# A two-layer graph network on one core: half of the bias on VectorE, and the source sort's values by one wide predicated copy

## The diff under test

The bias stays a matmul in the first half of a block; in the second half VectorE adds it to the residual rows, from a tile that holds it on all partitions, and the products start the PSUM bank. In the source sort, ScalarE writes the values with each pair exchanged into a second tile (and brings the values from PSUM after a turn), and VectorE replaces them by one predicated copy over all 512 columns, the mask read twice. VectorE now waits in each step for its own minimum before the maximum, and for the predicated copy before the next comparison. The exchanges of a block stand in ScalarE's program behind the next block's evictions.

```diff
-def network(nc, dve, done, asked, turned, K, V, m, dv, psgn, pstep, bank_k, bank_v):
+def network(nc, dve, done, settled, other_ready, asked, turned, K, V, other, m, psgn, pstep, bank_k):
...
+        turn_next = i + 1 < len(steps) and steps[i + 1][0] == "turn"
         if what == "stage":
-            pair = [t[:, :].rearrange("p (b h k) -> p b h k", h=2, k=k) for t in (K[cur], V, K[1 - cur])]
+            pair = [in_pairs(t[:, :], k) for t in (K[cur], K[1 - cur])]
             ka, kb = pair[0][:, :, 0, :], pair[0][:, :, 1, :]
-            va, vb = pair[1][:, :, 0, :], pair[1][:, :, 1, :]
             mm = m[:, i % 2, :].rearrange("p (b k) -> p b k", k=k)
-            kept = dv[:, :].rearrange("p (b k) -> p b k", k=k)
             dve.wait_ge(done, keys)
-            v.tensor_tensor(mm, ka, kb, ALU.is_gt)
-            dve.wait_ge(done, values)
-            ready = result(v.tensor_copy(kept, va))
+            after(dve, settled, moves)
+            compared = result(v.tensor_tensor(mm, ka, kb, ALU.is_gt))
+            lower = result(v.tensor_tensor(pair[1][:, :, 0, :], ka, kb, ALU.min))
             yield i
-            v.tensor_tensor(pair[2][:, :, 0, :], ka, kb, ALU.min)
-            dve.wait_ge(done, ready)
-            moved = result(v.copy_predicated(va, mm, vb))
+            dve.wait_ge(done, lower)
+            keys = result(v.tensor_tensor(pair[1][:, :, 1, :], ka, kb, ALU.max))
             yield i
-            keys = result(v.tensor_tensor(pair[2][:, :, 1, :], ka, kb, ALU.max))
-            dve.wait_ge(done, moved)
-            last = v.copy_predicated(vb, mm, kept)
+            stage += 1
+            dve.wait_ge(done, compared)
+            dve.wait_ge(other_ready, stage)
+            swaps = m[:, i % 2, :].rearrange("p (b h k) -> p b h k", h=1, k=k).to_broadcast([P, FREE // (2 * k), 2, k])
+            last = v.copy_predicated(in_pairs(V[:, :], k), swaps, in_pairs(other[:, :], k))
+            last.then_inc(asked if turn_next else settled, 1)
+            asks += turn_next
+            moves += not turn_next
             cur = 1 - cur
...
+            if what == "turn":
+                dve.wait_ge(turned, asks)
+                cur = stages_to_turn(steps[i + 1:]) % 2
+                last = v.tensor_copy(K[cur][:, :], bank_k[:, :])
...
+def exchanged(nc, act, settled, other_ready, turned, V, other, bank_v):
...
+        from_bank = i > 0 and steps[i - 1][0] == "turn"
+        if from_bank:
+            act.wait_ge(turned, turns)
+        else:
+            after(act, settled, moves)
+        of = bank_v if from_bank else V
+        made = nc.scalar.activation(in_pairs(other[:, :], k), in_pairs(of[:, :], k)[:, :, ::-1, :], mybir.ActivationFunctionType.Copy)
+        if from_bank:
+            made = nc.scalar.activation(V[:, :], bank_v[:, :], mybir.ActivationFunctionType.Copy)
+        made.then_inc(other_ready, 1)
+        moves += steps[i + 1][0] != "turn" if i + 1 < len(steps) else 1
+        yield
...
-                v.tensor_tensor(bias_row[:, :, :], bias_bc[0:1, 1:2, :].to_broadcast([1, 4, D]), bias_bc[0:1, 2:3, :].to_broadcast([1, 4, D]),
+                v.tensor_tensor(bias4[:, :, :], bias_bc[:, 1:2, :].to_broadcast([P, 4, D]), bias_bc[:, 2:3, :].to_broadcast([P, 4, D]),
                                 ALU.add).then_inc(bias_ready, 1)
+                dve.wait_ge(bias_ready, 1)
                 for b in range(NB):
                     j, s = b // RING, b % RING
                     after(dve, stored[s], 16 * j)
                     dve.wait_ge(res_loaded[s], 16 * (j + 1))
                     for k in range(2):
+                        if k == 1:
+                            v.tensor_tensor(rin[s][:, 4:8, :], rin[s][:, 4:8, :], bias4[:, :, :], ALU.add).then_inc(half_biased, 1)
+                            dve.wait_ge(half_biased, b + 1)
                         dve.wait_ge(prod[s], 2 * j + k + 1)
                         v.tensor_tensor(yo[s][:, k * 4:k * 4 + 4, :], ps[4 + 2 * (s % 2) + k][:, :].rearrange("p (r d) -> p r d", r=4),
                                         rin[s][:, k * 4:k * 4 + 4, :], ALU.add).then_inc(y_ready[s], 1)
...
-                pipeline(act, NB, (0, copy_T), (2, store))
+                def exchange(j, s, b):
+                    for _ in range(moved[b]):
+                        next(order[2])
+                unrolled(NB, (0, copy_T), (1, exchange), (2, store))
...
                     for k in range(2):
                         bank = ps[4 + 2 * (s % 2) + k]
-                        nc.tensor.matmul(bank[:, :], ones[0:1, :], bias_row[:, :, :].rearrange("o r d -> o (r d)"), start=True, stop=False)
+                        if k == 0:
+                            nc.tensor.matmul(bank[:, :], ones[0:1, :], bias4[0:1, :, :].rearrange("o r d -> o (r d)"), start=True, stop=False)
                         pe.wait_ge(hidT_ready[s], 2 * j + k + 1)
                         for r in range(4):
-                            mm = nc.tensor.matmul(bank[:, r * D:(r + 1) * D], hidT[s % 2][:, k * 4 + r, :], root, start=False, stop=r == 3)
+                            mm = nc.tensor.matmul(bank[:, r * D:(r + 1) * D], hidT[s % 2][:, k * 4 + r, :], root, start=k == 1, stop=k == 1 or r == 3)
                         mm.then_inc(prod[s], 1)
```

More of the change, by code:

```diff
@@ L240, in network @@
     steps = list(sort_steps())
-    asks, cur, results = 0, FIRST, [0]
+    asks, moves, cur, results, stage = 0, 0, FIRST, [0], 0
     def result(ins):
@@ L249, in network @@
     kk = K[cur][:, :].rearrange("p (b h k) -> p b h k", h=2, k=2)
-    keys = values = result(v.tensor_scalar(kk[:, :, 1, :], kk[:, :, 1, :], -1.0, None, ALU.mult))
+    keys = result(v.tensor_scalar(kk[:, :, 1, :], kk[:, :, 1, :], -1.0, None, ALU.mult))
     for i, (what, k) in enumerate(steps):
+        turn_next = i + 1 < len(steps) and steps[i + 1][0] == "turn"
         if what == "stage":
-            pair = [t[:, :].rearrange("p (b h k) -> p b h k", h=2, k=k) for t in (K[cur], V, K[1 - cur])]
+            pair = [in_pairs(t[:, :], k) for t in (K[cur], K[1 - cur])]
@@ L269, in network @@
-            last = v.copy_predicated(vb, mm, kept)
-            cur = 1 - cur
[L271 to L287, removed]
-        else:
-            dve.wait_ge(done, keys)
-            last = v.tensor_scalar(K[cur][:, :], K[cur][:, :], pstep[:, k - 9:k - 8], None, ALU.mult)
@@ L291, in network @@
[L291 to L295, removed]
-        else:
-            keys = values = result(last)
-        yield i + 1
-    dve.wait_ge(done, values)
+            stage += 1
+            dve.wait_ge(done, compared)
+            dve.wait_ge(other_ready, stage)
+            swaps = m[:, i % 2, :].rearrange("p (b h k) -> p b h k", h=1, k=k).to_broadcast([P, FREE // (2 * k), 2, k])
@@ new lines, in network @@
+            last = v.copy_predicated(in_pairs(V[:, :], k), swaps, in_pairs(other[:, :], k))
+            last.then_inc(asked if turn_next else settled, 1)
+            asks += turn_next
+            moves += not turn_next
+            cur = 1 - cur
+        else:
+            if what == "turn":
+                dve.wait_ge(turned, asks)
+                cur = stages_to_turn(steps[i + 1:]) % 2
+                last = v.tensor_copy(K[cur][:, :], bank_k[:, :])
+            elif k < 8:
+                q = 1 << k
+                kk = K[cur][:, :].rearrange("p (b k) -> p b k", k=4 * q)
+                dve.wait_ge(done, keys)
+                last = v.tensor_scalar(kk[:, :, q:3 * q], kk[:, :, q:3 * q], -1.0, None, ALU.mult)
+            elif k == 8:
+                kk = K[cur][:, :].rearrange("p (b h k) -> p b h k", h=2, k=256)
+                dve.wait_ge(done, keys)
+                keys = result(v.tensor_scalar(kk[:, :, 1, :], kk[:, :, 1, :], -1.0, None, ALU.mult))
+                yield i
+                dve.wait_ge(done, keys)
+                last = v.tensor_scalar(K[cur][:, :], K[cur][:, :], psgn[:, 0:1], None, ALU.mult)
+            else:
+                dve.wait_ge(done, keys)
+                last = v.tensor_scalar(K[cur][:, :], K[cur][:, :], pstep[:, k - 9:k - 8], None, ALU.mult)
+            if turn_next:
+                asks += 1
+                last.then_inc(asked, 1)
+            else:
+                keys = result(last)
@@ new lines, in network, with in_pairs @@
+        yield i + 1
+    dve.wait_ge(done, keys)
+    dve.wait_ge(settled, moves)
+def in_pairs(t, k):
+    return t.rearrange("p (b h k) -> p b h k", h=2, k=k)
+def exchanged(nc, act, settled, other_ready, turned, V, other, bank_v):
+    steps = list(sort_steps())
+    turns, moves = 0, 0
+    for i, (what, k) in enumerate(steps):
+        if what == "turn":
+            turns += 1
+        if what != "stage":
+            continue
+        from_bank = i > 0 and steps[i - 1][0] == "turn"
+        if from_bank:
+            act.wait_ge(turned, turns)
+        else:
+            after(act, settled, moves)
[6 more added lines that the diff above has]
+        yield
@@ L757, in order_schedule @@
```

(21 more changed lines are left out.)

## The program it belongs to

```python
h = relu(layernorm(x))
# first layer: two rounds of
#   agg[n] = sum over types of the mean over edges of that type into n of (h @ W[type])[src]
#   h      = agg + h @ root + bias          (relu after the first round)
x = x + h
h = relu(layernorm(x)) @ weight             # second layer, 4 heads
alpha = softmax over the edges that share src of leaky_relu(e_src[src] + e_dst[dst])
x = x + segment_sum(alpha * h[dst], src) + bias_gat
```

## Baseline

| quantity | before |
|---|---|
| median of 3 runs | 4663.81 us |
| lowest and highest | 4644.65 and 4675.44 us |
| profiled execution, its own time | 4641.19 us |
| span of its profile | 4639.4 us |
| busy PE, DVE, ACT, POOL over the whole span | 66%, 57%, 35%, 68% |
| DVE's first and last addition of a residual in the stage (L1137) | start at 1604.6 and 2205.3 us |

### Profiler output for the unedited kernel

How to read it: one execution, slowest core, us unless ns; L and a number is a source line. 1 busy time by engine, 2 the same in 40 slices (tenths; PEclk the granted TensorE clock), 3 DMA queues, 4 the chain that set the end, 5 groups by cost and what they waited for, 6 DMA issues and landing times. The chain is left out here.

```text
span 4639.4 us, 66136 instructions
## 1 busy us (share of the span) xinstructions
PE 3082.0 (66%) x15675; PEld 2481.2 (53%) x15675; DVE 2648.6 (57%) x8849; ACT 1634.1 (35%) x3704; POOL 3159.8 (68%) x2785
## 2 busy tenths in 40 slices
PE   0136666766665499999666666367777777458886
PEld 0136665544444376666444444266666666447775
DVE  9987776544444288883433333144444444588886
ACT  3348887433343122222222222145555545300000
POOL 0046776887788776664788788777777777337776
PEclk9998888888888678888888888655555555579998
DMA  1037998445554489998434455333333333124443
GB/s 37 0 119 255 307 308 284 37 48 69 68 70 64 97 290 307 350 354 306 49 35 57 65 71 69 33 95 106 106 102 107 102 106 102 59 95 155 154 152 110
DMA packets 345407, 614.87 MB, mean 133 GB/s; under 512 B 63039, under 2 KB 168118, under 8 KB 344886
## 3 DMA queue, kind: packets, MB, share of 16 engines
q0 software_dynamic: 177856, 181.84, 22.8%
q1 hardware_dynamic: 135030, 345.64, 21.6%
q10 hardware_dynamic: 32256, 84.42, 5.4%
HBM read 344.53 MB, written 267.12 MB: 132 GB/s over the span
## 5 line engine op out<-in xcount | busy, mean ns | idle before, releaser
L1358 PE MATMUL ps<-e_Sw,e_hid 128*128 128x512 f32 (+3 forms) x1600 | 630.3, 551 | 491.0 <-ACT e_hid L1325 247.8
L1409 POOL DMA_INDIRECT s_xin<-out,s_gidx x784 | 744.3, 949 | 247.9 <-issue 225.8
L1358 PEld LDWEIGHTS ps<-e_Sw,e_hid 128*128 128x128 f32 x1600 | 360.7, 236 | 763.3 <-ACT e_hid L1325 271.8
L1263 POOL DMA_INDIRECT out<-e_msg,put_i x398 | 629.1, 1581 | 143.3 <-SPq L1253 81.1
L1263 POOL DMA_INDIRECT y_scratch<-e_msg,put_i x398 | 618.4, 1554 | 142.3 <-SPq L1253 86.0
L1299 DVE TENSOR_SCALAR e_Sw<-ps,key_a,w_a 128x512 f32<-128x512 f32 (+3 forms) x800 | 433.3, 604 | 456.3 <-PE ps L1350 456.1
L1616 POOL DMA_INDIRECT out<-g_msg,g_pidx x392 | 385.7, 984 | 251.1 <-DVE g_msg L1656 136.8
L1338 ACT ACTIVATE e_msg<-ps 128x512 f32<-128x512 f32 x200 | 119.3, 597 | 989.2 <-DMA out<-e_msg,put_i 582.9
L1441 DVE TENSOR_TENSOR s_hid<-s_xin,bias_bc 128x1024 f32<-128x1024 f32 x98 | 121.2, 1237 | 505.3 <-DMA s_xin<-out,s_gidx 505.3
L1485 PE MATMUL ps<-ident,s_hid 128*128 128x128 f32 x784 | 192.8, 428 | 272.2 <-ACT s_hid L917 272.2
L1493 PE MATMUL ps<-wg,s_hidT 128*128 128x128 f32 x784 | 305.4, 493 | 67.3 <-ACT s_hidT L1466 67.3
(11 more groups left out here) (300 smaller groups left out, 6778.3 us busy)
## 6 DMA issues: line engine op xcount, KB each, us to landing
d_xin<-in_x SPq DMA_DIRECT2D x98, 512.0 KB, 5.9
y_scratch<-d_yo SPq DMA_DIRECT2D x98, 512.0 KB, 3.9
d_xin<-y_scratch SPq DMA_DIRECT2D x98, 512.0 KB, 8.1
d_rin<-in_x SPq DMA_DIRECT2D x98, 512.0 KB, 5.7
out<-d_yo ACTq DMA_DIRECT2D x98, 512.0 KB, 7.1
spool_scratch<-d_grow SPq DMA_DIRECT2D x126, 256.0 KB, 6.7
e_back<-spool_scratch ACTq DMA_DIRECT2D x126, 256.0 KB, 2.8
o_scratch<-s_xin SPq DMA_DIRECT2D x98, 256.0 KB, 2.0
```

What stands on the lines that cost most here:

```text
L1263: nc.gpsimd.indirect_dma_start(target, bass.IndirectOffsetOnAxis(ap=put_i[:, t:t + 1], axis=0), msg[b % RING][:, t % U, :], None, compute_ ...
L1358: mm = nc.tensor.matmul(ps[2 + s % 2][:, u * P:GRP], hid[s % 2][:, u, :], Sw[s % 2][:, u, u * P:GRP], start=u == 0, stop=u == U - 1)
L1409: nc.gpsimd.indirect_dma_start(xin[s][:, side * U + u, :], None, rows, bass.IndirectOffsetOnAxis(ap=gidx[s][:, side, u:u + 1], axis=0)).th ...
```

## Measured

Run time went down by 1.6%.

| kernel | median us | beside before's | ratio, 95% interval | stage us |
|---|---|---|---|---|
| whole change, first comparison | 4587.67 | 4666.89 | 0.9842 (0.98 to 0.9884) | 533.3 |
| whole change, second comparison, other chip | 4587.12 | 4653.55 | 0.9856 (0.9811 to 0.99) | 533.2 |

The kernel became faster by 1.4 to 1.6%, 66 to 79 us by the medians. So the stage gave 67 us. The two profiled executions lie 59 us apart (4641.19 and 4581.77 us): what lies outside the stage took 4038.7 us of the span before and 4046.7 us after, and 4036 to 4058 us over all profiles of this case. So the whole gain lies in the stage; whether the change costs the 8 us elsewhere is not shown.

The account below looks back on a forecast made before the run. TensorE, busy without a gap, was taken to bound the stage, with VectorE and DMA close behind; a block falling from 6.1 to about 5.6 us saves some 40 us, giving 4622 us, range 4575 to 4668 us (8 times in 10).

Parts of the forecast that it names:

- VectorE's account: VectorE in the second dense stage: savings in the sort against additions and waits, its own work the same or 20 us more.
- some 65 us: VectorE, second dense stage: cost of 98 half-bias additions at up to 690 ns, by the price of the residual's addition.
- some 60 us: Source sort on VectorE: one wide predicated copy replaces a copy and two predicated copies, saving 0.45 us over 136 steps.
- 10 us more: Source sort: VectorE saves this on the 14 value copies that ScalarE takes over.
- grows by 20 us: VectorE's own work in the stage stays as it was or grows by 20 us.
- The waits: Source sort on VectorE: new waits, two a step at about 0.1 us each, cost 27 us.
- becomes the limit together with DMA: Second dense stage: VectorE gains only its 137 us of waiting for TensorE, then limits the stage along with DMA.
- to about 5.6 us: Second dense stage: a block falls from 6.1 to about 5.6 us, some 40 us of the stage.
- Nothing elsewhere: Outside the second dense stage: no gain was expected in the rest of the kernel.
- The forecast's way to the slower side: Sort's blocks: VectorE needs over 6.3 us a block, TensorE's gain is lost, about 4690 us; slower by over 1%: 0.09.

## Review

### Why the prediction was right in kind and a size was off

The forecast was 4622 us, 42 us under before, by a cheaper second dense stage, with a wide range of 4575 to 4668 us and nearly the same chance for a gain over 1% as for a change within 1%; measured were 4587 us in both comparisons, 66 to 79 us under before.

The main cause of the gain is the half of the bias that left TensorE. TensorE was the limit, busy without a gap in the stage; its bias matmuls fell from 217.3 to 108.4 us in the same stretch of the two profiles, and the kernel before with this part of the change alone took 4606.26 us instead of 4653.55, its stage 555 us instead of 601. These 47 us alone are more than the 42 us that the forecast gave for the whole.

The second cause is the cheaper sort, and only on top of the first. Alone it took 4651.2 us against 4653.55 (ratio 0.9994, 0.9974 to 1.0013), since TensorE stayed busy 100 of 100 us and VectorE only waited more for its products, 187.8 us against 166.9. With the half bias VectorE becomes the limit, and there the new sort takes the stage from 555 to 533 us. An earlier comparison of the sort alone, on another chip, had shown 25 us; its profile had TensorE at a granted clock of 0.86 in the stage's first 100 us and a stage of 582.0 us, where the kernel before had 0.70, and two more profiles of the sort alone had 0.69 and 0.73, with stages of 603.6 and 597.7 us. So, as far as three profiles show, that gain came with the clock and was not the sort's own.

VectorE's account was forecast term by term, and its busy time came out close. For the 98 additions of the half bias the forecast had "some 65 us": with them alone VectorE was busy 498.6 us in the stage, before 439.2, so 59. For the new sort it had "some 60 us" and "10 us more" saved: with the additions and the new sort, but without its two new waits in each step, VectorE was busy 433.4 us, so 65 saved. In sum its work "grows by 20 us"; with the waits it was busy 458.7 us, 19.5 more than before. The agreement is in part luck. The waits were forecast at about 0.1 us each, 27 us together; they made VectorE's busy time 25 us longer, but they also leave short gaps that busy time does not count, and measured from start to start they took 0.12 and 0.22 us, some 39 us together.

The step that was off is the next one: that VectorE "becomes the limit together with DMA", so that a block falls from 6.1 only "to about 5.6 us" and the stage gives 40. (The two figures do not quite agree: 40 us over 98 blocks would be 5.7.) With 40 us less time and 20 us more work, only some 60 of the 137 us that VectorE waited for products would have gone; 83 went, from 137.2 to 53.8, and a block fell to about 5.4 us (533 us for 98 blocks). DMA did not hold it: its share had read 1.00 at 359 GB/s late in the stage, and after the change it moved 390 GB/s in the same stretch, at 1.02, and 400 GB/s at 1.03 without the two waits. The share adds up the time that packets took and can pass 1.00, so a reading of 1.00 does not say that the DMA engines are at their end. The Trainium skill, Perfetto Trace Analysis, section Identifying the Most-Contended Engine, calls occupancy misleading for DMA because there are 16 engines; by that rule the trace agrees, 1.00 at 359 and 1.02 at 390 GB/s.

What stands beside VectorE as the limit is GpSimd, whose pace has no term in the forecast. It needs 1.0 us and 0.3 us between two for each of 388 transfers, about 5.3 us for the four of a block, and from block 38 on SyncE writes gathered rows away in the same queue as the loads. As blocks get shorter they meet that pace: after the change the transfers and the 0.3 us between two fill 511 of the 524 us from the first transfer to the last, GpSimd's own waiting for rows to be written away fell from 67.8 to 7.6 us, and SyncE's queue waited 118.9 us for transfers, none of that before. With the two waits in each sort step taken out, VectorE is busy 25 us less, yet the stage is only 8 us shorter (525.4 against 533.3), the transfers' whole stretch 9 us, and the queue waits 226.2 us. "Nothing elsewhere", that no other stage gains, held.

The waits in the sort are not where the gain is. Without them the transfers took 1003 ns instead of 1018 and the kernel 4566.28 us beside 4654.32 (ratio 0.9813); the whole change measured 0.9842 and 0.9856 on other chips. So they win nothing, and whether they cost some microseconds these intervals cannot tell. The forecast's way to the slower side, that VectorE needs over 6.3 us a block, did not come.

What stays open: how much of the gain lies in TensorE's clock. In the stage's first 100 us the kernel before had 0.70 and 0.67 in two profiles, the half bias alone 0.84 and 0.86, the whole change 0.85 and 0.89. An estimate of what such a difference can be worth is the 16 to 22 us between the stages of the new sort alone at 0.86 and at 0.69 or 0.73, where TensorE was the limit; with gaps on TensorE it may be worth less, and the runs do not divide the two.

### What to carry to other kernels

Take work from the engine that is busy without a gap, and make room on the engine that takes it over: the second part was worth nothing alone, and some 20 us once the first was in. A DMA share near 1.00 was no ceiling here; look whether GB/s still rises from stretch to stretch. Compare a gain of half a percent a second time, on another chip, before you explain it. When one stage is shortened, check every engine that keeps its own pace in it, above all one whose results share an in-order queue with the loads.

### What the runs showed of the hardware

VectorE's predicated copy of 256 columns has two prices. The instructions that write the values, least, median and longest ns, in the kernel before and after:
```profile
L265 DVE COPY_PREDICATED V_c<-l_m,V_c x136: 415/437/732, 1610.5 to 2094.0; 128x256 f32<-128x256 int32 x136
```
```profile
L269 DVE COPY_PREDICATED V_c<-l_m,l_other x136: 716/728/804, 1603.6 to 2044.1; 128x512 f32<-128x512 int32 x136
```
Put beside the order of the sort's steps, all 44 copies of L265 with pairs 1 or 2 columns apart took 0.71 to 0.73 us, all 92 with 4 or more 0.42 to 0.45 us; the mean of the wide copy is 0.72 to 0.74 us at every distance. So the change saves most in the early phases of the sort, where short distances prevail.

GpSimd's transfers were held for several microseconds in one kernel. With half of the bias left out and nothing in its place, 26 of 388 took over 2 us, against 3 in the kernel before, 1 with the half bias on VectorE and the old sort, and none in the whole change, with its two waits in each sort step or without. Two of them in order of time:
```profile
1671.18 4.07 POOL L935 DMA_INDIRECT early<-y_scratch,gat_i  x1 [0.30 <-issue]
1675.55 4.64 POOL L935 DMA_INDIRECT early<-y_scratch,gat_i  x1 [0.30 <-issue]
```
VectorE ran without a gap in the same microseconds: the old sort's steps of long distance, and between them the two additions of a residual. The second transfer ends at 1680.19, inside the additions that began at 1679.28; the first at 1675.25, inside those of 1674.34. The Trainium skill, SBUF — State Buffer, section Who interferes with whom, says that VectorE and GpSimd share a pair of ports which one instruction holds whole, and that two-port VectorE operations block GpSimd; the trace agrees that a transfer can be held, with 4.64 us against the usual 0.94, and shows besides that it can stay held over a dozen instructions in a row. That the ports hold it is not shown, nor which operation does. The old sort and a busy VectorE are not enough: with the half bias beside the same sort VectorE was busy 94 to 99 of 100 us, and 1 transfer of 388 was over 2 us. There VectorE's longest stretch without a gap was 6.5 us, in the kernel with the 26 long transfers 25.7 us. The new sort does not show it with VectorE at 98 of 100 us, but its stretches are no longer than 5.4 us, so the runs do not divide its operations from its gaps.

TensorE's granted clock in the stage's first 100 us came out at 0.70 and 0.67 in two profiles of the kernel before and at 0.86, 0.69 and 0.73 in three of the new sort alone, with TensorE busy throughout in each. The value is a mix of the two levels (1.2 and 2.4 GHz, 0.5 and 1.0 of this number). The new sort's stages were 582.0, 603.6 and 597.7 us, some 20 us between executions of one kernel.
